# One-scalar running maxima in place of elementwise maxima and halvings for the gate's largest integer

**Profile.** The page is one execution under the profiler, slowest core; times in us unless marked ns, Lnnn a source line. Parts: engine busy times, 40 slices in busy tenths (PEclk is TensorE's granted clock), DMA queues, the critical chain, the costliest instruction groups (busy, mean ns, idle before and its releaser), DMA issues.

```text
span 132.9 us, 1959 instructions
## 1 busy us (share of the span) xinstructions
PE 114.5 (86%) x582; PEld 82.7 (62%) x582; DVE 114.1 (86%) x333; ACT 82.2 (62%) x162; POOL 33.2 (25%) x58
## 2 busy tenths in 40 slices
PE   6999989999999999999999998975999940059990
PEld 4678767558565688887665677864888510036870
DVE  5778989879998999969978599888898999799892
ACT  3245277636666777888447045276868999991740
POOL 2005600360347920033000375546011030100000
PEclk9999999999999999999999999999999999555999
DMA  4997000000219934232000000000000000000004
GB/s 104 322 419 320 8 0 0 0 0 5 79 46 285 379 115 108 101 86 64 15 5 0 0 0 2 0 0 5 2 0 0 0 2 0 0 0 0 0 5 158
DMA packets 4413, 8.76 MB, mean 66 GB/s; under 512 B 417, under 2 KB 1825, under 8 KB 4146
## 3 DMA queue, kind: packets, MB, share of 16 engines
q1 hardware_dynamic: 4400, 8.63, 19.4%
q10 hardware_dynamic: 2, 0.00, 0.0%
HBM read 8.07 MB, written 0.56 MB: 65 GB/s over the span
## 4 chain that ended last, share of the span: by engine, by line
PE 55%; DVE 23%; issue 10%; ACT 5%; POOL 4%; DVEq 0%; POOLq 0%; ACTq 0%
PE bank L1510 8%; PE bank L1459 6%; PE bank L1461 6%; PE bank L1464 5%; PE bank L1490 4%; PE bank L1337 4%; DVE amax_u L1203 3%; DVE amax_g L1203 3%; PE bank L1363 2%; PE bank L1358 2%; PE bank L1357 2%; PE bank L1343 2%; DVE hidden L1245 2%; DVE nx L1250 2%; DVE inv L1127 2%
## 5 line engine op out<-in xcount | busy, mean ns | idle before, releaser
L591 ACT ACTIVATE hidden<-bank 128x512 f32<-128x512 f32 x32 | 18.6, 595 | 15.7 <-PE bank L1464 15.6
L1337 PE MATMUL bank<-zero 128*128 128x256 f16 x110 | 18.1, 323 | 11.4 <-ACT ng L740 10.1
L1337 PEld LDWEIGHTS bank<-zero 128*128 128x128 f16 x110 | 12.4, 115 | 15.3 <-ACT ng L740 11.0
L1459 PE MATMUL bank<-xhi,we_hi 128*128 128x512 f32 x32 | 17.1, 533 | 0.0
L437 POOL TENSOR_TENSOR rstd<-var,neg_half 128x4 f32<-128x4 f32 x7 | 7.1, 1015 | 22.7 <-DVE var L796 22.7
L1461 PE MATMUL bank<-xhi,we_lo 128*128 128x512 f32 x32 | 12.6, 395 | 0.0
L1464 PE MATMUL bank<-xlo,we_hi 128*128 128x512 f32 x32 | 12.0, 395 | 0.0
L1510 PE MATMUL bank<-hidden,wexp 128*128 128x512 f32 x24 | 11.9, 592 | 0.0
L450 POOL TENSOR_TENSOR we_lo<-wexp,we_hi 128x256 fp32r<-128x256 f32 (+1 forms) x8 | 8.0, 1008 | 11.8 <-DVE gate L967 8.6
L1038 DVE TENSOR_TENSOR low_parts<-hidden,high_parts 128x512 fp32r<-128x512 f32 x12 | 9.4, 787 | 0.9 <-ACT high_parts L597 0.8
L1032 DVE TENSOR_TENSOR hidden<-hidden,q_exp 128x512 f32<-128x512 f32 x12 | 8.7, 740 | 0.8 <-DMA q_exp<-gates 0.5
(11 more groups left out here) (283 smaller groups left out, 295.1 us busy)
## 6 DMA issues: line engine op xcount, KB each, us to landing
wexp<-in_experts SPq DMA_DIRECT2D x2, 1024.0 KB, 7.9
q_exp<-gates SPq DMA_DIRECT2D x6, 256.0 KB, 3.2
q_soft<-gates SPq DMA_DIRECT2D x6, 256.0 KB, 3.8
wq<-in_lpbq SPq DMA_DIRECT2D x1, 576.0 KB, 9.8
stream<-in_x SPq DMA_DIRECT2D x2, 256.0 KB, 4.0
xn<-gates SPq DMA_DIRECT2D x1, 512.0 KB, 6.2
x<-gates SPq DMA_DIRECT2D x1, 512.0 KB, 7.0
pa<-in_packa SPq DMA_DIRECT2D x1, 325.5 KB, 3.2
```

The lines of the kernel that those rows point to most:

```text
L591: act.activation(ge[p % NB][:, :], bank[4 + p % NB][:, :], ACT.Gelu).then_inc(gelu_done, 1)
L1337: mm(bank[b][:, 0:256], zero16[:, 0:128], zero16[:, 0:256], start=True, stop=True)
L1459: mm(out_, w_hi[e][:, k], half(xhi, h), start=True, stop=False)
```

**Starting point.**

| what | value |
|---|---|
| time, median of 3 runs | 134.56 us (133.93 to 134.71) |
| time of the profiled execution | 134.62 us |
| span of the profile | 132.9 us |
| busy over the span: PE, DVE, ACT, POOL | 86%, 86%, 62%, 25% |
| 108 to 111 us: DVE, ACT, PE busy | 2.65, 2.94, 0.00 us |
| `largest_n` reduction, DVE | 0.42 us from 111.63 us |
| `largest_s`, `largest_q`, ACT | 0.28 us from 112.56 us, 0.21 us from 112.87 us |
| `sq` of the last chunk, ACT | 1.06 us from 109.99 us |
| `largest_product`, DVE | 0.22 us from 113.28 us |
| maximum over six columns (`amax_u`), DVE | 0.16 us from 108.14 us |

**Reference program.**

```python
def act_qdq(x):
    qmax = 32767.0
    scale = jnp.maximum(jnp.max(jnp.abs(x)) / qmax, 1e-12)
    return jnp.clip(jnp.round(x / scale), -qmax - 1.0, qmax) * scale
x = act_qdq(x)
up = act_qdq(x @ lpbq_dequant(w_up).T)
gate = act_qdq(x @ lpbq_dequant(w_gate).T)
sig = fixed_qdq_u16(jax.nn.sigmoid(gate))
gate = act_qdq(gate * sig)
o = act_qdq(gate * up)
return o @ lpbq_dequant(w_down).T
```

**Change tried.** Each chunk gets one `tensor_scalar` that multiplies by 1, takes the maximum with a constant below every value, and accumulates the maximum of the chunk into a column of `largest_c`; the elementwise result goes to `npos` and is not read. A reduction of the three columns ends it. The instruction for chunk 0 stands where the first elementwise maximum stood and waits for one chunk of `ng` instead of two; the other two and the reduction stand where the rest stood.

```diff
+        largest_c = sb("largest_c", [128, IC])
...
-            def larger(out, a, b):
-                return step(dve.tensor_tensor(out, a, b, ALU.max))
+            def largest_of(c):
+
+                dve.wait_ge(ng_ready, c + 1)
+                return step(dve.tensor_scalar(npos[:, :], ng[:, c, :], 1.0, -2.0 * QMAX, ALU.mult, ALU.max,
+                                              accum_out=largest_c[:, c:c + 1]))
 
             def largest_steps(n):
 
-                dve.wait_ge(ng_ready, IC)
                 dve.wait_ge(dve_step, n)
-                n = larger(npos[:, :], npos[:, :], ng[:, IC - 1, :])
-                width = TOKENS // 2
-                while width >= 256:
-                    dve.wait_ge(dve_step, n)
-                    n = larger(npos[:, 0:width], npos[:, 0:width], npos[:, width:2 * width])
-                    width //= 2
-                dve.wait_ge(dve_step, n)
-                dve.tensor_reduce(largest_n[:, :], npos[:, 0:256], X, ALU.max).then_inc(largest_n_ready, 1)
+                dve.tensor_reduce(largest_n[:, :], largest_c[:, :], X, ALU.max).then_inc(largest_n_ready, 1)
...
             n = gate_product(0, n)
-            dve.wait_ge(ng_ready, 2)
-            m = larger(npos[:, :], ng[:, 0, :], ng[:, 1, :])
+            largest_of(0)
             product_max("u", 5)
             max_over("u", IC * HALVES)
             dve.wait_ge(sq_ready, 1)
             n = gate_product(1, n)
             multiplier("u")
-            largest_steps(m)
+            dve.wait_ge(dve_step, largest_of(1))
+            largest_steps(largest_of(2))
             dve.wait_ge(sq_ready, 2)
             largest_product(gate_product(2, n))
```

**Estimate beforehand.** The prediction took VectorE's order of work as the bound: third gate product 1.3 us later, about 0.3 us absorbed, the rest moving as a block, plus 1.0 us. It forecast 135.5 us, range 134.3 to 136.1 us.

**After the run.** New time over old: 1.008, so slower.

With the change the kernel takes 135.22 us (134.84 to 135.74, median of 13 runs), and the kernel before, measured beside it, 134.42 us (133.65 to 134.78, 13 runs). The ratio is 1.008 with a 95% interval of 1.0062 to 1.0098: 0.8 to 1.3 us slower, clear of noise. The profiled execution's span is 133.5 us.

A forecast was written before the change was run, and what follows sets the result against it.

The forecast's parts named there:

- The price of a pass: On VectorE, an accumulating pass over 1024 columns was put at 420 + 768 = 1190 ns, one column per nanosecond.
- the read of the accumulator: On VectorE, reading the accumulator was to add 0.08 us to each accumulating pass.
- The sum on VectorE: Up to the third gate product: first pass 0.5 us later, other two with small reduction 0.8 us more, together 1.3 us.
- The slack: Ahead of the second gated product, VectorE idles 0.23 us for ScalarE; about 0.3 us absorbed, ScalarE only about 0.9 us behind.
- The way out that the prediction named: VectorE's accumulating passes run at two or four columns per cycle, at most 0.7 us; only 0.2 us gained, time 134.4 us.

**Why the prediction was right.**

The main cause, outright: a maximum along the columns goes at about one column per nanosecond on VectorE, in both forms that ran here (a plain reduction and an accumulating tensor_scalar, 1212 ns for 1024 columns each), and an elementwise maximum of 16-bit integers at about two (0.52 ns a column). The change removed work whose columns mostly went at the quick rate (1024, 1024, 512 and 256 columns elementwise, and only 256 reduced) and put three full reductions of 1024 columns in its place, on the engine whose order sets the end of this stage. What went took 0.69, 0.69, 0.42, 0.29 and 0.42 us, 2.51 us in all; what came takes three times 1.21 us and 0.16 us, 3.79 us: 1.28 us more, where the third gate product starts 1.31 us later. With the accumulation alone taken out of the three passes, so that the maximum over most columns is left out, a pass fell from 1212 to 420 ns and the kernel took 133.95 us against 134.22 us before, ratio 0.9993 (0.9967 to 1.0019), where the change has 1.008. With plain reductions of 1.21 us in place of the passes the ratio is 1.008 as well.

- **The price of a pass.** The prediction put it at 1190 ns plus 0.08 us for the read of the accumulator, from a reduction of 256 columns and one accumulating instruction of 128. The pass takes 1212 ns. That the slope came out is in part luck, since the two rows differ in instruction, type and memory (int16 in SBUF, f32 in PSUM); the runs bear it out with 1.03 ns a column for the plain reduction, (1212 - 420) / 768, and for the accumulating form. The read was priced too high: it takes 0.08 us, but it starts before the row of its pass has ended, and with plain reductions, which have no read, the third gate product started only 0.03 us sooner. By the Trainium skill, page "VectorE: DVE Perf Modes", section "The perf-mode tier table (the rule you actually need)", tensor_reduce runs at 1x, and on bf16 data in SBUF tensor_tensor at 2x and tensor_scalar at 4x. The traces, on int16, agree in order: 1.21, 0.69 and 0.42 us for 1024 columns; with accumulation the tensor_scalar has the price of the reduction.
- **The sum on VectorE.** Forecast: the first pass delays the up maximum and its multiplier by 0.5 us, the late ones add 0.8 us, the third gate product starts 1.3 us later. The traces show 0.53 us with the early pass alone, 0.77 us with the late ones alone, and 1.31 us with both. The 0.8 us came from 2.6 us for the two late passes and the small reduction; by the prediction's own prices, reads included, these make 2.70 us, and the trace has 2.62 us (110.25 to 112.87 us), mostly because the reads cost next to nothing.
- **The slack.** Forecast: 0.3 us is absorbed because VectorE waits for ScalarE ahead of the second gated product, and ScalarE falls behind by less. ScalarE's integers of the gate product start 0.81 us later (10.77 us after the first gate product, against 9.96), against 0.9 forecast; VectorE's idle 0.23 us is gone, and a row that waits for nothing starts about 0.09 us before the end of the row ahead of it, which makes the 0.3 us; 1.31 us become 1.01 us, which the first store shows too.
- **The time.** 1.0 us was forecast on 134.56 us, hence 135.5; measured is 135.22 us beside 134.42 us for the kernel before, a ratio of 1.008 where the forecast's was 1.007. The forecast leaned on the kernel before at its first three runs; against the runs beside it the difference is 0.8 us by the medians and 1.1 us by the ratio.
- **One step missed.** The way out that the prediction named, passes at two or four columns per cycle and so at most 0.7 us long, was to gain up to 0.2 us, as much as lay between the end of the largest sigmoid and the joined maximum. The kernel with the accumulation taken out had such passes (1024 columns in 420 ns), and its gain by the trace is zero, while its ratio of 0.9993 (0.9967 to 1.0019) would allow both: the joined maximum came only 0.1 us sooner, and then the gated products waited for ScalarE's integers, which ScalarE starts 9.96 us after the first gate product in both kernels, behind the up integers. The step took the wait at one join for the only one. It did not touch the forecast itself, since it priced only the branch that didn't happen.

What the times alone don't show: with only the first pass exchanged (chunk 1 left out of the largest integer) the ratio was 1.0036 (1.0012 to 1.006), with only the late ones 1.0046 (1.0027 to 1.0065), with the whole change 1.008 (1.0062 to 1.0098), and each interval holds both a full and a partly absorbed delay. That 0.3 us is absorbed rests on the traces, one execution each, which agree with each other to 0.02 us.

**What to carry to other kernels.**

Count instructions last and columns first: an accumulating output turns a quick elementwise pass into a full reduction, here from 0.42 to 1.21 us, so elementwise maxima and halvings of 16-bit data down to 256 columns before one short reduction can beat fewer, longer instructions. When a chain can be sped up or slowed down, look for the idle time ahead of its next joins on both engines: slack absorbs a delay once, and the other engine's order can take a gain whole. Two half changes that each lose little can lose more together than the sum, here 0.22 and 0.47 us alone and 1.01 us together.

**What the runs showed of the hardware.**

A tensor_scalar from int16 to int16 in SBUF takes 420 ns for 1024 columns, a tensor_tensor maximum 690 ns, and a maximum along the columns, as a plain reduction or as the accumulating tensor_scalar, 1212 ns. Reading the accumulator is an instruction of 0.08 us that hides almost wholly: behind the first pass it starts together with the next instruction (both at 107.54 us), and two passes of which the second waits for the first start 1.24 us apart (110.25 and 111.49 us).

TensorE's granted clock came back sooner in the kernel after: it was 1.00, which is 2.4 GHz, over 122 to 124 us, where the kernel before has 0.73 as the mean of a stretch that began at the lower level, 1.2 GHz (0.50 over 120 to 122 us). In both TensorE had been running its filling matmuls, from 118.28 and from 117.88 us; why the clock rose sooner in one stays open. The matmuls ahead of the last maximum ended early enough for TensorE to idle 0.60 us for it, and nothing else gained: from the last multiplier (124.15 us after, 123.56 us before) to the first store it is 6.12 and 6.11 us.
